# Writing out the loops over the bodies of an attention and feed-forward kernel, with constants in place of registers

### Which function is being tuned?

```python
def attention(query, key, value, mask, Wq, Wk, Wv, Wo):
    q = apply_rope((query @ Wq).reshape(b, t, 32, 128))
    k = apply_rope((key @ Wk).reshape(b, t, 8, 128))
    v = (value @ Wv).reshape(b, t, 8, 128)
    logits = 30 * tanh(einsum(q, k) * 0.0883883 / 30)      # per key/value head, 4 query heads each
    weights = softmax(where(mask, logits, -1e30))
    return einsum(weights, v).reshape(b, t, 4096) @ Wo

def ffn(h, ...):
    query = h @ Wq.T
    scores = (query @ Wr.T) @ (aux_keys @ Wr.T).T / sqrt(48) + log_rel
    top 8 of 128 slots -> softmax(query . aux_keys / 8 + log_rel) -> weighted aux_values @ Wvd.T @ Wvu.T
    gate from the variance of h and gelu(h @ Wu1.T + bu1) @ Wu2.T
    return h + gate * aux_out

x = x + attention(layernorm(x), ctx, ctx, ...)
x = x + ffn(layernorm(x), ...)
```

### What does the change do?

Every loop over the bodies, and SyncE's loop over the weight chunks, is written out in Python. The body number is then always an integer when the program is built: all slices have constant offsets, all semaphore waits constant counts, and `pe.snap`, which kept three offsets in registers, is gone. The order of work on each engine, the tiles, the waits and the counts are otherwise the same. (The line numbers of the file move by 20 as blank lines at its top are dropped.)

```diff
         def wait(eng, s, value):
-            if not isinstance(value, int) or value > 0:
+            if value > 0:
                 eng.wait_ge(s, value)
...
-        def walk(eng, body):
-            for n in range(2):
-                body(n, ln=n + 2)
-            with eng.Fori(2, GROUP_MAJOR - 1) as n:
-                body(n)
-            for n in range(GROUP_MAJOR - 1, LAST):
-                body(n)
+        def walk(body):
+            for n in range(LAST):
+                body(n, ln=n + 2 if n < 2 else None)
...
-            with sp.Fori(CHUNKS + 3, KV_HEADS * CHUNKS - 1) as chunk:
+            for chunk in range(CHUNKS + 3, KV_HEADS * CHUNKS - 1):
                 load_next_w(chunk)
...
             def body(n, ln=None):          # TensorE
                 m = n + 1
-                here = pe.snap(weights_of(n - 1)) if not isinstance(n, int) else weights_of(n - 1)
-                there = pe.snap(weights_of(m)) if not isinstance(n, int) else weights_of(m)
-                g = pe.snap(group_of(m)) if not isinstance(n, int) else group_of(m)
-                adds = not (isinstance(n, int) and n == 0)
+                here, there, g = weights_of(n - 1), weights_of(m), group_of(m)
+                adds = n > 0
...
-            walk(pe, body)
+            walk(body)
...
-            walk(act, body)
+            walk(body)
...
-            walk(pool, body)
+            walk(body)
...
-            walk(dve, body)
+            walk(body)
```

More of the change, by code:

```diff
@@ L224, in kv_of @@
         def kv_of(n):
-            return n // NG if not isinstance(n, int) or n < GROUP_MAJOR else KV_HEADS - 2 + n % 2
+            return n // NG if n < GROUP_MAJOR else KV_HEADS - 2 + n % 2
         def group_of(n):
-            return n % NG if not isinstance(n, int) or n < GROUP_MAJOR else (n - GROUP_MAJOR) // 2
+            return n % NG if n < GROUP_MAJOR else (n - GROUP_MAJOR) // 2
         def weights_of(n):
@@ L234, in carries @@
         def carries(n, first):
-            if isinstance(n, int) and first <= n < LAST and (n - first) % 2 == 0:
+            if first <= n < LAST and (n - first) % 2 == 0:
                 return (n - first) // 2
@@ L341, in project_q @@
                 for c in range(KC):
-                    if isinstance(m, int) and m == 0 and h == 0:
+                    if m == 0 and h == 0:
                         pe.wait_ge(xt_lo, c + 1)
@@ L512, in body @@
                 m = n + 1
-                here = pe.snap(weights_of(n - 1)) if not isinstance(n, int) else weights_of(n - 1)
-                there = pe.snap(weights_of(m)) if not isinstance(n, int) else weights_of(m)
-                g = pe.snap(group_of(m)) if not isinstance(n, int) else group_of(m)
-                adds = not (isinstance(n, int) and n == 0)
+                here, there, g = weights_of(n - 1), weights_of(m), group_of(m)
+                adds = n > 0
                 first, second = carries(n, FFN_FIRST), carries(n, FFN_SECOND)
-                sets_up = isinstance(n, int) and n == FFN_SETUP
+                sets_up = n == FFN_SETUP
                 pe.wait_ge(q_lo, QPK * (n + 1))
@@ L522, in body @@
                 score(n, 1)
-                pe.wait_ge(xt_lo, KC * (n + 2) if isinstance(n, int) and n < NG - 1 else KC * NG)
-                if not isinstance(n, int) or n < GROUP_MAJOR - 1:
+                pe.wait_ge(xt_lo, KC * (n + 2) if n < NG - 1 else KC * NG)
+                if n < GROUP_MAJOR - 1:
                     pe.wait_ge(w_split, m + CHUNKS - 1)
@@ L541, in body @@
                             slot_logits(first, pv_ps[1])
-                        pe.wait_ge(ctx_split, n + 2 if isinstance(n, int) and n < NG - 2 else NG + 1)
+                        pe.wait_ge(ctx_split, n + 2 if n < NG - 2 else NG + 1)
                         project_k(m, there, g)
@@ L559, in body @@
                     if adds:
-                        if isinstance(n, int) and n > GROUP_MAJOR + 1:
+                        if n > GROUP_MAJOR + 1:
                             pe.wait_ge(w_split, W_SPLITS)
@@ L584, in body @@
                 values(n, 0)
-                if isinstance(n, int) and n == GROUP_MAJOR:
+                if n == GROUP_MAJOR:
                     pe.wait_ge(w_split, GROUP_MAJOR + CHUNKS + 3)
@@ L806, in body @@
                 p_high(n, 0)
-                if isinstance(n, int) and n == GROUP_MAJOR - 1:
+                if n == GROUP_MAJOR - 1:
                     split_chunk_hi(n + AHEAD)
                 q_high(m, 1)
-                if isinstance(n, int) and n == FFN_SETUP:
+                if n == FFN_SETUP:
                     act.wait_ge(rk_ps, 1)
@@ L844, in body @@
                 a_high(n, 0)
-                if ln is None and not (isinstance(n, int) and n >= GROUP_MAJOR):
-                    split_chunk_hi(n + AHEAD + (isinstance(n, int) and n == GROUP_MAJOR - 1))
+                if ln is None and n < GROUP_MAJOR:
+                    split_chunk_hi(n + AHEAD + (n == GROUP_MAJOR - 1))
                 a_high(n, 1)
@@ L1024, in body @@
                     ctx_low(NG - 1, PART // 2, PART // 2, 1)
-                if isinstance(n, int) and n == LAST - 1:
+                if n == LAST - 1:
                     open_power(NG - 2)
-            walk(pool, body)
+            walk(body)
             mask_keys(LAST)
@@ L1302, in body @@
                     if h == 2:
-                        if isinstance(n, int) and n == GROUP_MAJOR:
+                        if n == GROUP_MAJOR:
                             split_w_lo(KV_HEADS * CHUNKS - 2, w_raw[:, :], 0, V_PART)
-                    if h == 1 and isinstance(n, int) and n == GROUP_MAJOR - 1:
+                    if h == 1 and n == GROUP_MAJOR - 1:
                         split_w_lo(n + AHEAD, w_raw[:, :])
@@ L1312, in body @@
                     gelu(first)
-                if ln is None and not (isinstance(n, int) and n >= GROUP_MAJOR):
-                    split_w_lo(n + AHEAD + (isinstance(n, int) and n == GROUP_MAJOR - 1), w_raw[:, :])
-                if isinstance(n, int) and n == LAST - 1:
+                if ln is None and n < GROUP_MAJOR:
+                    split_w_lo(n + AHEAD + (n == GROUP_MAJOR - 1), w_raw[:, :])
+                if n == LAST - 1:
                     open_statistics(NG - 2, range(TPG))
                 a_low(n, 1)
-                if isinstance(n, int) and n == LAST - 1:
+                if n == LAST - 1:
                     open_variance(NG - 2)
                 v_low(m)
-                if isinstance(n, int) and n == LAST - 1:
+                if n == LAST - 1:
                     open_normalise(NG - 2)
```

### Where does the old version spend its time?

One profiled execution on the slowest core, in us unless ns is written; L12 is line 12 of the kernel. 1 busy time (PEld: TensorE's weight loads), 2 busy tenths in 40 slices (PEclk: granted clock), 3 DMA queues, 4 the chain that ended last, 5 costly groups with the idle time before them and its releaser, 6 DMA issues.

```text
span 1166.0 us, 20563 instructions
## 1 busy us (share of the span) xinstructions
PE 1104.7 (95%) x7016; PEld 577.4 (50%) x7016; DVE 999.8 (86%) x1304; ACT 383.9 (33%) x648; POOL 463.5 (40%) x367
## 2 busy tenths in 40 slices
PE   5859999999999999999999999999999999999886
PEld 2434455555555545555555555545555544554433
DVE  7988888888889888888888889888988879869787
ACT  3443333333332222333333332233333223332324
POOL 3666533333333443333333333444433343243414
PEclk9889999999999999999999999999999999999998
DMA  9100100000000000000000000001010000000003
GB/s 371 40 3 23 42 23 22 22 22 22 22 22 6 17 22 22 22 22 22 22 22 22 22 22 13 9 22 46 24 63 1 1 1 1 1 1 1 1 1 144
DMA packets 9250, 35.37 MB, mean 30 GB/s; under 512 B 1152, under 2 KB 1280, under 8 KB 8448
## 3 DMA queue, kind: packets, MB, share of 16 engines
q1 hardware_dynamic: 8640, 33.86, 8.2%
q10 hardware_dynamic: 576, 1.05, 0.2%
HBM read 30.71 MB, written 4.19 MB: 30 GB/s over the span
## 4 chain that ended last, share of the span: by engine, by line
PE 74%; DVE 15%; issue 4%; POOL 3%; ACT 3%; DMA 0%; DVEq 0%; SPq 0%; POOLq 0%; ACTq 0%
PE out_ps L322 24%; PE proj_ps L346 22%; PE proj_ps L322 13%; PE score_ps L378 4%; PE pv_ps L390 4%; PE score_ps L371 3%; DVE rot_s L1085 3%; DVE rden L1121 1%; DVE rot_c L1082 1%; PE pv_ps L322 1%; DVE rot_c L1090 1%; DVE attn L1048 1%; POOL rot_c L944 1%; POOL qT L939 1%; DVE xn L1070 1%
## 5 line engine op out<-in xcount | busy, mean ns | idle before, releaser
L346 PE MATMUL proj_ps<-xT,w 128*128 (+1 forms) x1536 | 358.9, 384 | 9.8 <-DVE rot_s L1085 9.0
L322 PE MATMUL out_ps<-w,attn 128*128 (+1 forms) x1536 | 352.0, 379 | 1.3 <-DVE xT L1077 1.1
L346 PEld LDWEIGHTS proj_ps<-xT,w 128*128 (+1 forms) x1536 | 148.8, 99 | 215.2 <-issue 47.0
L939 POOL TENSOR_TENSOR qT<-rot_c,qT 128x512 f16<-128x512 f32 x128 | 148.7, 1162 | 251.7 <-ACT qT L681 251.7
L322 PEld LDWEIGHTS out_ps<-w,attn 128*128 128x128 f16 x1536 | 149.6, 98 | 184.2 <-issue 4.3
L1121 DVE RECIPROCAL rden<-score_ps 128x512 f32<-128x512 f32 x64 | 214.6, 3352 | 1.3 <-POOL e L979 0.9
L974 POOL TENSOR_TENSOR e<-e,mask 128x512 f32<-128x512 f32 x64 | 80.7, 1286 | 261.9 <-ACT e L788 261.9
L1085 DVE TENSOR_TENSOR rot_s<-proj_ps,sin_q 64x512 f32<-64x512 f32 x256 | 176.2, 688 | 3.4
L681 ACT CAST qT<-rot_c 128x512 f16<-128x512 f32 x128 | 79.1, 618 | 261.6 <-DVE rot_c L1090 245.0
L1082 DVE TENSOR_TENSOR rot_c<-proj_ps,cos_q 128x512 f32<-128x512 f32 x128 | 84.5, 660 | 67.1 <-PE proj_ps L346 66.9
L696 ACT CAST prob<-e 128x512 f16<-128x512 f32 x64 | 39.5, 618 | 280.2 <-POOL e L979 280.2
(11 more groups left out here) (179 smaller groups left out, 912.4 us busy)
## 6 DMA issues: line engine op xcount, KB each, us to landing
w_raw<-weights_dram SPq DMA_DIRECT2D x28, 640.0 KB, 3.8
x_res<-x_dram SPq DMA_DIRECT2D x3, 1024.0 KB, 16.0
out_dram<-x_res SPq DMA_DIRECT2D x12, 256.0 KB, 2.0
w<-weights_dram SPq DMA_DIRECT2D x4, 640.0 KB, 9.3
cT<-ctx_t_dram SPq DMA_DIRECT2D x2, 1024.0 KB, 11.6
x_res<-x_dram SPq DMA_DIRECT2D x4, 256.0 KB, 3.7
xT<-ctx_t_dram SPq DMA_DIRECT2D x1, 1024.0 KB, 18.9
c_raw<-ctx_t_dram SPq DMA_DIRECT2D x2, 512.0 KB, 12.5
```

The lines of the kernel that those rows point to most:

```text
L322: last = nc.tensor.matmul(out_ap, a, b, start=i == 0, stop=i == len(terms) - 1)
L346: last = nc.tensor.matmul(proj_ps[h % 2][:, :], wt(parity, a, WQ + c * QPK * DH + h * DH, DH), xt(xT, g, b, c), start=c == 0 and i == 0, s ...
L939: nc.gpsimd.tensor_tensor(qT[:, 1, h, :], rot_c[:, h % 2, :], qT[:, 0, h, :], ALU.subtract).then_inc(q_lo, 1)
```

### How long did it take before?

| | |
|---|---|
| time before, median of 3 | 1167.39 us (1167.33 to 1168.04) |
| span of the profiled execution | 1166.0 us, 20563 instructions |
| TensorE busy | 1104.7 us, 95% |
| VectorE busy | 999.8 us, 86% |
| ScalarE, GpSimd busy | 383.9 us (33%), 463.5 us (40%) |
| granted TensorE clock, 100 to 1100 us | 1.00 |
| looped bodies 3 to 21, 154.89 to 758.21 us | TensorE busy 603.32 of 603.32 us, VectorE 525.30 |
| looped body 22, 758.21 to 789.97 us | TensorE 31.76 of 31.76 us, VectorE 27.65 |
| written-out body 23, 789.97 to 821.38 us | TensorE 30.94 of 31.41 us, VectorE 28.46 |
| written-out body 24, 821.38 to 853.02 us | TensorE 30.95 of 31.64 us, VectorE 28.02 |
| transfers of instructions | 34 packets, 0.47 MB |

### What was predicted before the run?

The prediction took TensorE's own work to bound the looped bodies: 0.90 us less in each of 21 value projections, 1167.4 - 18.9 = 1148.5 us. With a few tenths possibly lost at the loop's edges it forecast 1148.7 us, range 1146.8 to 1152.5.

### Did it help?

The kernel now needs 1.5% less time.

The changed kernel takes 1150.64 us (median of 4, 1149.44 to 1151.39), the kernel before 1167.61 us in the same comparison. The ratio is 0.985, 95% interval 0.9836 to 0.9864: 17.0 us less, faster by 1.4 to 1.6%. The predicted time was 1148.7 us, with a range of 1146.8 to 1152.5.

What follows compares the result with a forecast made beforehand.

Steps and rivals of the forecast that it cites:

- What the bound is: Looped bodies: TensorE has no idle time in 603 us of nineteen, so only shortening its own work counts.
- The cost of a pair: Value projection, 48 short matmuls: 3.75 us looped, 2.85 us written out, so 0.90 us a body, 18.9 us over 21.
- count of operations: Register operations in TensorE's weight-load queue: about 40 of 46 ns to a projection in the looped body.
- VectorE's room: Attention eviction before the second value product: ends at 787.75 us; about 0.5 us left once the product starts 0.90 us earlier.
- The rival with half the gain: Looped bodies: VectorE gives back half, about 9.5 us less gain, 1158 us; no separate chance given.
- VectorE's wait for ScalarE's copy: VectorE after the second value product: its 0.87 us wait follows from that product and moves with it.
- The rival on the slow side: Instruction fetch of twenty more bodies stalls TensorE 1 us in each of 21 bodies: 1169.5 us; chance of slower 0.03.
- The term that was off: Written-out bodies and tail: they move as a block; a few tenths of a us may be lost at the loop's edges.

### Why was the prediction right, and which terms were off?

**Main cause.** The time fell because TensorE no longer does register arithmetic between the short matmuls of the value projection. These 48 pairs of weight load and 128-column matmul took 3.75 us with offsets from registers and 2.85 us with constants, in each of 21 bodies in which TensorE is all but never idle (0.85 us of 668); bodies 2 to 22 became 18.58 us shorter. The proof by taking back: with everything written out but sixteen of TensorE's bodies, which were a loop of eight bodies with constant offsets, the projection stayed at 2.85 us and the kernel took 1153.5 us; with registers for the offsets of the value projection alone in that loop, the projection went to 3.85 us (median) and the kernel to 1172.4 us.

**What the bound is.** The prediction said that in the looped bodies only TensorE's own work counts. This held: with TensorE alone written out, and loops and registers left on the other engines, the kernel took 1150.8 us, the same as the full change (1150.6 us).

**The cost of a pair.** The prediction read it from two projections of the same trace, one in the last looped body and one in a body that was already written out, and took 0.90 us a body; the stretch of the 21 bodies shows 18.58/21 = 0.885. The last looped body took 31.77 us, among the longest of the loop (31.74 to 31.77 us, but for the first), so its 0.90 is at the upper end. The sum of 18.9 us compares with 18.58 measured. Its count of operations was loose: about 40 to a projection came from a row that also holds those of other projections on that line. With register offsets in the value projection alone there were 37 for each. The count is not a term of the sum.

In the short matmuls a pair starts every 2.79/48 = 58 ns, and one FUSED_REGOPS, the register operation in TensorE's weight-load queue, lasts 46 ns. The price can be seen inside one projection. Two stretches of it before the change, two at the same distance from its start after it (columns: stretch, length, busy us of matmuls and of weight loads with their numbers, granted clock, DMA share, GB/s), and the register operations of the second stretch before:

```profile
785.46:786.30 0.84, 0.84 (x15) 0.84 (x16) 1.00 0.00 0
786.30:789.10 2.80, 2.80 (x37) 2.26 (x33) 1.00 0.00 0
...
737.42:738.26 0.84, 0.84 (x15) 0.84 (x16) 1.00 0.00 0
738.26:740.17 1.91, 1.91 (x37) 1.84 (x33) 1.00 0.00 0
...
L322 PEldq FUSED_REGOPS  x20: 46/46/46, 786.4 to 788.8; - x20
```

The first sixteen weight loads take 0.84 us with and without register offsets, although register operations run among them: instructions issued ahead cover these. The rest, up to 0.04 us ahead of the second value product, takes 2.80 us in place of 1.91, and (2.80 - 1.91)/20 = 44 ns for each operation in it, nearly the 46 ns that one lasts. In the long matmuls a pair starts every 2.59/12 = 216 ns, and there the same operations cost nothing: the four query projections have 37 of them a body (777 in 21 bodies) among as many pairs, 48, and twelve pairs take 2.75 us in both kinds of body:

```profile
L346 PEldq FUSED_REGOPS  x777: 46/46/227, 122.2 to 775.3; - x195
...
771.66 2.75 PE L346 MATMUL proj_ps<-xT,w 128*128 x12
803.42 2.75 PE L346 MATMUL proj_ps<-xT,w 128*128 128x512 f16 x12
```

**VectorE's room.** The prediction worked out that the attention eviction would end about 0.5 us before TensorE needs it, and did not hand the gain back as in body 23. Measured: 739.71 against 740.21 us, 0.50 us, and the bodies have no idle time. The rival with half the gain (1158 us) did not come about. The eviction behind VectorE's wait for ScalarE's copy moved along with the product, as the prediction had it (it starts 1.50 us after the product, before and after), but the wait did not keep its length: VectorE's idle time ahead of it shrank from 0.53 + 0.87 to 0.25 + 0.25 us. VectorE has as much work as before in a shorter body and gave up idle time for it, which cost nothing.

**Fetching the longer program.** The rival on the slow side was that fetching twenty more bodies stalls TensorE, to 1169.5 us. Transfers of instructions went from 0.47 to 1.11 MB. From 150 to 790 us, where the kernel before moved no instructions at all, the changed kernel moved 46 packets of them, 0.66 MB, and TensorE has no wait for issue from 125 to 1110 us. Straight code was fetched in time.

**The term that was off.** The prediction said that the written-out bodies and the tail move as a block, and that at most a few tenths are lost. Bodies 23 to 30 did (293.91 and 293.94 us), but in the profiled execution of the changed kernel the start was 0.52 us longer and the tail 1.63 us (82.19 to 83.82), which is 16.4 us of gain in place of 18.58. The tail's granted clock was 0.90 in place of 0.93 there. It is most likely no cost of the change: with TensorE alone written out, a profiled execution had this row for the same stretch (length, busy us of each engine, then clock, DMA share and GB/s),

```profile
1064.98:1147.20 82.22, 65.19 (x292) 32.14 (x290) 63.26 (x123) 30.50 (x55) 32.80 (x21) 0.94 0.14 52
```

a tail of 82.2 us at a clock of 0.94, and executions of the changed kernel itself spread from 1149.4 us (mean clock 0.988) to 1151.4 us (0.984). The kernel before varies as much: fifteen further executions took 1167.4 to 1169.9 us (mean clock 0.988 to 0.981), so that the 1167.4 us from which the prediction started lies at their lower end. The fastest of them and the fastest with TensorE alone written out, 1149.1 us, differ by 18.3 us. How far the clock falls in the tail differs from one execution to the next; that the change has no part in this is argued from these executions, not shown by a run that holds the clock.

### To carry to other kernels

On an engine that is never idle, look at the shortest instructions of a loop first: once the instructions issued ahead are used up, register arithmetic between them costs about its own time (here 44 ns for an operation of 46 ns, against a pair's 58 ns), while between long ones (216 ns a pair) it is free here. A loop and its written-out neighbours in one trace give this price before anything is built. Write out such an engine's loop in full: unrolled halfway, as a loop of four bodies for TensorE, it took 1168.7 us, no less than the kernel before, as 18.0 us were lost around its four jumps back. The other engines' loops can stay, as they cost nothing here.

### What did the runs show of the hardware?

TensorE's jump back left no idle time in a loop of one body (the branch instruction took 215 ns) and cost 3.0 to 6.4 us for loops of four and eight bodies, where the branch took 3.3 to 4.6 us. In the kernel before, no instruction was transferred from 150 to 790 us, while TensorE turned in its loop of one body: its instructions stay at hand. The program with TensorE's loop of four bodies holds sixteen bodies less than the one without loops (0.52 MB for twenty of them, by the run with TensorE alone written out), and yet moved 1.27 MB of instructions in place of 1.11: its loop is transferred anew at each turn. At each jump of a long loop a packet of 16 KB moved 0.9 to 1.6 us after the branch began, and the branch ended 2.3 to 3.1 us later. That the branch waits for this transfer is argued from this order, not shown by a run of its own; at what length between one and four bodies it begins was not tried.

After TensorE's idle time of 2.75 us at the jump of the loop of eight bodies, the clock in the next body was granted at 0.95 on average, between full speed (2.4 GHz) and the lower level (1.2 GHz), and the body took 1.6 us longer. In the loop of four bodies the clock stayed at 1.00 after the first jump, with 2.94 us idle, and fell after the other three: to 0.91 behind an idle time of 3.05 us, where the body took 2.85 us longer. One short wait can thus cost again nearly as much as it lasted, or nothing.
